# One tuned kernel, three edits: maxima read two PSUM banks at a time, two banks for the value pass, one joined step for the column attention, and gates kept by features

## The chip, the cores and the metric

The kernel runs on one core of one Trainium2 chip. The metric is device time in microseconds (us) for one execution of the whole program, the median of the runs taken. The engines are TensorE (PE; its weight loads are listed as PEld), VectorE (DVE), ScalarE (ACT), GpSimd (POOL) and SyncE (SP, which here only issues DMAs). Matmul results land in PSUM, 8 banks of 512 float32 values per partition; VectorE and ScalarE read them from there.

## The reference, cut to what matters

Eight sequences of 1025 tokens with 64 features pass through a tokeniser and eight layers. Three of the layers are attentions that the change touches:

```python
# L0: differential attention, 16 score heads, gated output
attn = jax.nn.softmax(dots, axis=-1)
attn = attn[:, :, 0] - lam * attn[:, :, 1]
out = (out - mu) * jax.lax.rsqrt(var + LN_EPS) * ln_gamma + ln_beta
...
gates = x @ Wg + bg
out = out * jax.nn.sigmoid(gates)
return out @ Wout + bout
...
# L2: relative attention, 8 heads, a bias by distance
attn = jax.nn.softmax(attn + bias[None], axis=-1)
...
# L3: column attention: softmax over the queries (axis=1)
q = x @ Wq.T; k = x @ Wk.T; v = x @ Wv.T
s = jax.nn.softmax(s, axis=1)
return jnp.einsum('bnm,bmd->bnd', s, v)
...
# L3 again: grouped causal attention with 4 query heads
att = jax.nn.softmax(scores, axis=-1)
```

## The kernel before, in words

The program tokenises all eight sequences once and then loops over them; the loop body runs the eight layers one after the other. A layer is a row of steps. Each step is a block in which the five engines run their own instruction lists and meet through semaphores; at its end stands a barrier of all engines. Tokens are laid out as 9 tiles of 114, or as 3 chunks of 342.

Three layers share one core routine, `stacked_attention`: the differential attention (16 heads), the relative attention (8) and the grouped causal one (4). Heads go in groups of four. A stage is one group of heads and one chunk of queries: 36 units of work where there is no mask. Every stage passes over its scores twice.

- The query-major pass (`query_major`, called A below): one bf16 matmul per unit (L707) puts a 114x342 block of scores, queries on the partitions, into a PSUM bank. VectorE takes its row maximum (L833), then frees the bank by the semaphore `taken`. Three banks (3, 4, 5) take turns, so unit n waits for unit n-3. When a stage is done, its maxima are negated (L810), transposed on TensorE, split into three bf16 parts on POOL and written by DMA into extra rows of q.
- The value pass (`key_major`, called V): the scores again, with keys on the partitions (L727) and the maxima subtracted by the extra rows, in one bf16 matmul. ScalarE raises them (L796) and frees the bank by `raised`. Again three banks (0, 1, 2) take turns. After each four V units, one per head, `weigh` (called W; L743) multiplies the raised blocks of the four units before with the values, four matmuls side by side in float32.

The order on TensorE is written out at build time. In the overlapped part it is A V A V A V A V W, with A running about 68 units ahead of V (`lead`). TensorE runs its list strictly in order, so an A that waits for its bank holds up the V behind it, and the other way round. The first 68 A units have no V beside them, and the last 62 V units have no A. VectorE also carries the `combine` work of each finished stage, eight small operations in the differential core, one after each maximum.

In the differential attention POOL finishes each stage's heads (norm, gamma, beta, and a multiplication with the gates, L683), and VectorE those of the last stage (L844 to L847). The gates come from the head of the layer: nine matmuls by token tiles (L1333) and five sigmoids (L1362). After the core, VectorE copies the transposed heads out of PSUM (L1505) for the output projection.

The column attention's beginning consists of separate steps: `normalise`, `to_features`, `feature_products` for q and k, `token_products` for v, `mask_pad_values`, and then the step with its scores (L2247), maxima, exponentials and sums.

Of the kernel before, what the change touches and what calls it, by code (L numbers as in the profile page):

```python
# [32 lines left out]
def build(nc, A, scratch, out, stop_after=LAST):  # L33
# [30 lines left out]
    with stack:  # L64
# [27 lines left out]
        for name, cols in (("cq", 64), ("ckv", 64), ("lq", 64), ("lqs", 64),  # L92
                           ("lk", 64), ("lks", 64), ("lv", 64), ("lcv", 64), ("gWq", 64), ("gWk", 64), ("gWv", 64), ("fv", 32), ("fo", 64), ("router", 8)):
            W[name] = sb("w_" + name, [64, cols])
# [56 lines left out]
        own_gates = of_late(5714, 256 * NT)[0:PT].rearrange("p (t n) -> p t n", n=256)  # L151
# [11 lines left out]
        def bcast(ap, n):  # L163
# [22 lines left out]
                 (W["gWq"][:, :], A["L3_attn_WqT"]), (W["gWk"][:, :], A["L3_attn_WkT"]), (W["gWv"][:, :], A["L3_attn_WvT"]),  # L186
# [336 lines left out]
        def stacked_attention(nh, d, scr_q, scr_k, shared_keys, width, shared_values, causal, bias, keys_each, pair_buffers, ring_tiles, n_stores, combine, normed_heads=None):  # L523
# [80 lines left out]
            with step("scores_a", "taken", "scores_b", "raised", "summed", "max_ready", "turn_full", "turn_free",  # L604
# [41 lines left out]
                def _(pool):  # L646
# [23 lines left out]
                    for _, _, kind, s in turns:  # L670
# [3 lines left out]
                        elif normed_heads:  # L674
# [3 lines left out]
                            if s < NS - 1:  # L678
# [4 lines left out]
                                finish(nc.gpsimd.tensor_tensor(heads, heads, rows[2], ALU.mult))  # L683

                @block.tensor
                def _(pe):
# [29 lines left out]
                    def key_major(n):  # L716
# [66 lines left out]
                def _(act):  # L783
# [7 lines left out]
                    for n, (s, j, u) in enumerate(units_b):  # L791
# [4 lines left out]
                        nc.scalar.activation(ring(m, u), PS[0:PT, n % 3, 0:CW], ACT.Exp).then_inc(raised, 1)  # L796
# [7 lines left out]
                def _(dve):  # L804
                    link = chain(dve, linked)

                    def negate(s):
                        n_kc = stages[s][1] + 1 if causal else NC
                        dve.wait_ge(taken, first[s + 1])
                        nc.vector.tensor_reduce(neg[:, s % 2, 0:G, :], part[:, s % 2, 0:G, :, 0:n_kc], AX.X, ALU.max, negate=True).then_inc(max_ready, 1)  # L810
# [20 lines left out]
                    for n, (s, u, t, kc) in enumerate(units_a):  # L831
                        dve.wait_ge(scores_a, n + 1)
                        nc.vector.tensor_reduce(part[:, s % 2, row_of(u), t % 3, kc:kc + 1], PS[0:PT, 3 + n % 3, 0:CW], AX.X, ALU.max).then_inc(taken, 1)  # L833
                        if n + 1 == first[s + 1]:
                            negate(s)
                        due[0] = n + 1
# [4 lines left out]
                    if normed_heads:  # L841
                        dve.wait_ge(finished, 5 * (NS - 1) + 1)
# [4 lines left out]
                        link(nc.vector.tensor_tensor(heads, heads, rows[2], ALU.mult))  # L847
# [442 lines left out]
        def differential_head(buffers):  # L1290
# [12 lines left out]
            with step("linked", "variance", "normed", "turned", "x_low", "x_high", "product", "first_part", "rest", "second_part", "second_late",  # L1303
# [5 lines left out]
                def _(pe):  # L1309
# [19 lines left out]
                    for j in range(5):  # L1329
                        if j >= 3:  # L1330
                            pe.wait_ge(valued, j - 2)
                        for t in range(2 * j, min(2 * j + 2, NT)):
                            last = nc.tensor.matmul(PS[0:PT, (20 + j) % 8, 256 * (t % 2):256 * (t % 2) + 256], tile(xT, t), W["aWg"][:, :], start=True, stop=True)  # L1333
                        last.then_inc(product, 1)

                @block.scalar
                def _(act):
# [20 lines left out]
                    for j in range(5):  # L1358
                        t0, t1 = 2 * j, min(2 * j + 2, NT)
                        act.wait_ge(product, 18 + j)  # L1360
                        bank = PS[0:PT, (20 + j) % 8, 0:256 * (t1 - t0)].rearrange("p (t n) -> p t n", n=256)
                        nc.scalar.activation(own_gates[:, t0:t1, :], bank, ACT.Sigmoid).then_inc(gated, 1)  # L1362
# [53 lines left out]
        def differential_attention():  # L1416
# [14 lines left out]
            def operands_of(s):  # L1431
# [3 lines left out]
                return of_stage(s), rstd, gamma, beta, own_gates[:, 3 * c:3 * c + 3, 64 * g:64 * g + 64].rearrange("p t (i n) -> p t i n", i=2)  # L1435
# [28 lines left out]
            with step("turned", "copied", "output", "gathered", "folded_out", "added") as (block, turned, copied, output, gathered, folded_out, added):  # L1464
# [33 lines left out]
                def _(dve):  # L1498
# [717 lines left out]
        def column_attention():  # L2216

            normed()
            x64 = xT[0:64]
            q, k = FA[0:64, 0, :], FA[0:64, 1, :]  # L2220
# [310 lines left out]
```

## Time and profile before

| | |
|---|---|
| median of 3 runs | 8625.09 us (8619.26 to 8633.97) |
| profiled execution | 8615.87 us, of which the span of its instructions 8614.3 us |
| PE busy | 76% of the span, granted clock 0.81 on average |
| DVE busy | 56% |
| ACT busy | 41% |
| POOL busy | 14% |

The profile records one execution. Busy shares are means over stages of very different kinds, so the sections below look at one sequence out of the eight: its differential core stands at 429 to 704 us from the start, its relative core at 901 to 1047, its column attention from 1122, and its grouped core at 1239 to 1306. The granted clock is 0.5 or 1.0 at any moment: TensorE at 1.2 or 2.4 GHz.

### The profile page before, as it was taken

The page shows a single profiled execution, that of the slowest core. Times are in us where ns is not written, and L with a number is a line of the kernel's source. Part 1 is how long each engine was busy: PE and PEld are TensorE (multiplying, and loading weights), DVE is VectorE, ACT ScalarE, POOL GpSimd, SP SyncE. Part 2 cuts the span into 40 slices and gives each one's busy share as a digit, 9 for nine tenths or more (in the row PEclk, how much of TensorE's full clock was granted, in tenths as well). Part 3 has the DMA queues.
Part 4 walks back from the last instruction along what each step waited for, and adds up shares of the span by engine and source line. Part 5 has one row for each costly group of instructions (what it writes and reads, how often), then busy time and mean ns, then how long its engine had stood idle before and what let it go on. Part 6 is the DMA issues. An engine that isn't in the chain of part 4 may idle for free. (4 is left out here: it accounts for less than half of the span.)

```text
span 8614.3 us, 112394 instructions
## 1 busy us (share of the span) xinstructions
PE 6580.7 (76%) x38053; PEld 3398.6 (39%) x38053; DVE 4856.1 (56%) x11496; ACT 3514.4 (41%) x8218; POOL 1175.0 (14%) x1713
## 2 busy tenths in 40 slices
PE   4797876968678786778769786696876978677876
PEld 2243433434434443334434343343443434333443
DVE  2485644856367644666348564485635755367644
ACT  1164422735246342454325452364523625245342
POOL 0011101210022101121011110111101210012101
PEclk9898877978679787788778886798877978689787
DMA  1210012001020001200012001200103000020001
GB/s 49 55 30 1 16 33 67 16 12 25 13 68 16 15 21 33 55 8 16 21 38 59 1 16 33 67 16 1 30 19 67 16 15 21 23 66 9 16 21 35
DMA packets 239836, 245.28 MB, mean 28 GB/s; under 512 B 75228, under 2 KB 184096, under 8 KB 239040
## 3 DMA queue, kind: packets, MB, share of 16 engines
q1 hardware_dynamic: 229984, 221.70, 11.0%
q10 hardware_dynamic: 9216, 15.77, 0.7%
q8 instruction: 318, 5.21, 0.2%
q14 instruction: 318, 2.61, 0.1%
HBM read 158.74 MB, written 77.24 MB: 27 GB/s over the span
## 5 line engine op out<-in xcount | busy, mean ns | idle before, releaser
L833 DVE TENSOR_REDUCE partmax<-PS 114x1 f32<-114x342 f32 x5760 | 2617.5, 505 | 697.5 <-PE PS L707 552.2
L796 ACT ACTIVATE P<-PS 114x342 f32<-114x342 f32 x4192 | 1626.2, 460 | 1279.9 <-PE PS L727 877.6
L707 PE MATMUL PS<-k_pair,q_pair 96*114 96x342 bf16 (+1 forms) x1584 | 614.0, 431 | 353.4 <-PEq L52 202.8
L743 PE MATMUL PS<-P,vv 114*32 114x342 f32 x8384 | 821.8, 467 | 0.0
L796 ACT ACTIVATE gates<-PS 114x342 f32<-114x342 f32 x1424 | 553.3, 461 | 203.6 <-PE PS L727 173.7
L707 PE MATMUL PS<-FB 96*114 96x342 bf16 (+1 forms) x1584 | 539.4, 357 | 13.1 <-DVE partmax L833 11.8
L707 PEld LDWEIGHTS PS<-k_pair,q_pair 96*114 96x114 bf16 (+1 forms) x1584 | 245.2, 156 | 697.3 <-DVE partmax L833 328.6
L727 PE MATMUL PS<-q_pair,k_pair 99*114 99x342 bf16 (+1 forms) x1584 | 500.9, 326 | 0.0
L707 PE MATMUL PS<-tmp 96*114 96x342 bf16 (+1 forms) x1296 | 483.0, 412 | 16.7 <-DVE partmax L833 14.3
L727 PE MATMUL PS<-FB 99*114 99x342 bf16 (+1 forms) x1584 | 461.7, 323 | 8.2 <-ACT P L796 4.1
L727 PE MATMUL PS<-parts 99*114 99x342 bf16 (+1 forms) x1296 | 408.4, 318 | 61.3 <-ACT P L796 44.9
L707 PE MATMUL PS<-parts 96*114 96x342 bf16 (+1 forms) x1296 | 422.0, 331 | 26.5 <-DVE partmax L833 26.5
L727 PE MATMUL PS<-tmp 99*114 99x342 bf16 (+1 forms) x1296 | 411.9, 320 | 3.7 <-ACT P L796 3.7
L1542 PE MATMUL PS<-ident,xn 114*64 114x114 f32 x360 | 76.7, 397 | 436.7 <-DVE xn L1529 436.7
L1534 POOL TENSOR_TENSOR stat<-stat,minus_half 114x9 f32<-114x9 f32 x56 | 100.7, 1798 | 1870.3 <-DVE stat L1525 1870.3
L707 PEld LDWEIGHTS PS<-FB 96*114 96x114 bf16 (+1 forms) x1584 | 216.4, 138 | 305.6 <-DVE partmax L833 281.1
L1020 DVE TENSOR_TENSOR FA<-FA,PS 85x342 f32<-85x342 f32 x384 | 194.7, 507 | 249.8 <-ACT FA L990 237.5
L1912 ACT ACTIVATE FA<-PS 128x684 bf16<-128x684 f32 x384 | 283.7, 741 | 86.1 <-PE PS L1895 65.2
L939 PE MATMUL PS<-xT,gammaT 64*85 64x342 f32 x768 | 276.6, 485 | 49.9 <-POOL FB L999 49.9
L1561 ACT ACTIVATE gammaT<-xT 64x342 f32<-64x342 f32 x120 | 58.4, 487 | 623.5 <-DVE xT L1551 460.1
L707 PEld LDWEIGHTS PS<-tmp 96*114 96x114 bf16 (+1 forms) x1296 | 193.1, 149 | 300.4 <-DVE partmax L833 281.4
L1429 POOL TENSOR_TENSOR stat<-stat,minus_half 114x6 f32<-114x6 f32 x96 | 127.9, 1333 | 1233.1 <-DVE stat L1460 1233.1
(477 smaller groups left out, 11418.5 us busy)
## 6 DMA issues: line engine op xcount, KB each, us to landing
P<-scr_w SPq DMA_DIRECT2D x384, 171.0 KB, 3.3
scr_qa<-parts SPq DMA_DIRECT2D x16, 384.8 KB, 5.7
scr_ka<-P SPq DMA_DIRECT2D x16, 384.8 KB, 6.5
scr_qa<-parts SPq DMA_DIRECT2D x24, 256.5 KB, 8.4
scr_ka<-P SPq DMA_DIRECT2D x24, 256.5 KB, 7.4
q_pair<-scr_qa SPq DMA_DIRECT2D x32, 192.4 KB, 3.9
tmp<-scr_qa SPq DMA_DIRECT2D x32, 192.4 KB, 5.4
scr_qa<-parts SPq DMA_DIRECT2D x8, 769.5 KB, 8.5
```

The costliest lines, as they stand in the source:

```text
L707: last = nc.tensor.matmul(o[:, 0:CW], q[0:rows_a, t // 3, PT * (t % 3):PT * (t % 3) + PT], chunk(k[0:rows_a], kc), start=True, stop=not (m ...
L727: last = nc.tensor.matmul(o[:, 0:CW], tile(k[0:rows_b], j), q[0:rows_b, c, :], start=True, stop=not (masked or biased))
L743: last = nc.tensor.matmul(accumulator(s, u), vv[:, j, 32 * v:32 * v + 32], ring(m, u), start=(j == 0), stop=(j == n_keys(stages[s][1]) - 1))
L796: nc.scalar.activation(ring(m, u), PS[0:PT, n % 3, 0:CW], ACT.Exp).then_inc(raised, 1)
L833: nc.vector.tensor_reduce(part[:, s % 2, row_of(u), t % 3, kc:kc + 1], PS[0:PT, 3 + n % 3, 0:CW], AX.X, ALU.max).then_inc(taken, 1)
L939: nc.tensor.matmul(PS[0:F, bank, 0:CW], w_in[0:64, e, F * j:F * j + F], chunk(xT[0:64], c), start=True, stop=True)
L1020: nc.vector.tensor_tensor(hid(n, j), hid(n, j), other, ALU.mult).then_inc(weighted, 1)
L1429: finish(nc.gpsimd.tensor_tensor(of_heads(2, s), of_heads(1, s), minus_half[:, 0:6], ALU.pow))
L1534: nc.gpsimd.tensor_tensor(stat[:, 0, 0:NT], stat[:, 3, 0:NT], minus_half[:, :], ALU.pow).then_inc(variance, 1)
L1542: last = nc.tensor.transpose(PS[0:64, c, PT * t:PT * t + PT], src[:, 3 * c + t, :], ident[0:PT, 0:PT])
L1561: nc.scalar.activation(chunk(x2[64:128], c), chunk(xT[0:64], c), ACT.Copy).then_inc(x_high, 1)
L1912: nc.scalar.activation(in_ring(sgb, n), PS[:, banks(n), 0:CW], ACT.Sign).then_inc(signed, 1)
```

## The change

Four places change.

1. In `stacked_attention`, A takes four banks (2 to 5) and VectorE reads two neighbouring banks with one instruction, 114x2x342 in and 114x2 out. Each instruction raises `taken` once, so an A that begins a pair waits until the pair before the last has been read, and the second A of a pair waits for nothing. VectorE takes one `combine` operation after each pair.
2. V keeps two banks (0 and 1): unit n waits until unit n-2 has been raised.
3. The gates are computed by features (six matmuls of 128x342 and six sigmoids in place of nine and five) and multiplied into the copy of the transposed heads; the multiplication on POOL, and the one on VectorE for the last stage, go away.
4. The column attention becomes one step: chunks are normalised, transposed and multiplied as they come, q and k come from one joined weight `gWqk` of 128 columns, k is copied by VectorE and q and v by ScalarE, and the clearing of FA's upper half on POOL stands ahead of POOL's part of the normalisation.

```diff
-                        if n >= 3:
-                            pe.wait_ge(taken, n - 2)
+                        if n >= 4 and n % 2 == 0:
+                            pe.wait_ge(taken, n // 2 - 1)
                         q, k, h = operands(s, u)
-                        o = PS[0:PT, 3 + n % 3, :]
+                        o = PS[0:PT, 2 + n % 4, :]
...
-                        if n >= 3:
-                            pe.wait_ge(raised, n - 2)
+                        if n >= 2:
+                            pe.wait_ge(raised, n - 1)
                         q, k, h = operands(s, u)
-                        o = PS[0:PT, n % 3, :]
+                        o = PS[0:PT, n % 2, :]
...
-                        nc.scalar.activation(ring(m, u), PS[0:PT, n % 3, 0:CW], ACT.Exp).then_inc(raised, 1)
+                        nc.scalar.activation(ring(m, u), PS[0:PT, n % 2, 0:CW], ACT.Exp).then_inc(raised, 1)
...
-                    for n, (s, u, t, kc) in enumerate(units_a):
-                        dve.wait_ge(scores_a, n + 1)
-                        nc.vector.tensor_reduce(part[:, s % 2, row_of(u), t % 3, kc:kc + 1], PS[0:PT, 3 + n % 3, 0:CW], AX.X, ALU.max).then_inc(taken, 1)
-                        if n + 1 == first[s + 1]:
+                    for n in range(0, NA, 2):
+                        s, u, t, kc = units_a[n]
+                        apart = NC if causal and stages[s][1] == 0 else 1
+                        place = (s % 2 * G + u) * 3 * NC + t % 3 * NC + kc
+                        dve.wait_ge(scores_a, n + 2)
+                        nc.vector.tensor_reduce(partmax[:, place:place + apart + 1:apart], PS[0:PT, 2 + n % 4:4 + n % 4, 0:CW], AX.X, ALU.max).then_inc(taken, 1)
+                        if n + 2 == first[s + 1]:
                             negate(s)
...
-                                finish(nc.gpsimd.tensor_tensor(heads, heads, rows[2], ALU.mult))
...
-                        nc.vector.tensor_copy(chunk(turned_heads[:, n % 2, :], n // 2), PS[:, n, 0:CW]).then_inc(copied, 1)
+                        gate = chunk(own_gates[:, n % 2, :], n // 2)
+                        nc.vector.tensor_tensor(chunk(turned_heads[:, n % 2, :], n // 2), PS[:, n, 0:CW], gate, ALU.mult).then_inc(copied, 1)
...
+                    turn(pe, xn, normed, turned)
+                    for c in range(NC):
+                        low_landed(pe, c, x_low)
+                        nc.tensor.matmul(PS[:, 3 + c, 0:CW], W["gWqk"][:, :], chunk(xT[0:64], c), start=True, stop=True).then_inc(product, 1)
+                    for t in range(NT):
+                        last = nc.tensor.matmul(O(t), tile(xT[0:64], t), W["gWv"][:, :], start=True, stop=True)
```

The first place to see this is TensorE in the middle of the differential core, one A V A V A V A V W of its list. L707 is A, L727 is V and L743 is W; step_1 is `taken`, step_3 is `raised`. Before:

```order
L707 MATMUL PS<-parts 114x342 [waits step_1]
L727 MATMUL PS<-q_pair,k_pair 114x342 [waits step_3]
L707 MATMUL PS<-parts 114x342 [waits step_1]
L727 MATMUL PS<-q_pair,k_pair 114x342 [waits step_3]
L707 MATMUL PS<-parts 114x342 [waits step_1]
L727 MATMUL PS<-tmp 114x342 [waits step_3]
L707 MATMUL PS<-parts 114x342 [waits step_1]
L727 MATMUL PS<-tmp 114x342 [waits step_3]
L743 MATMUL PS<-P,vv 32x342 [waits step_3]
L743 MATMUL PS<-P,vv 32x342 x3
```

The same place in the changed kernel, where A is L706, V is L726 and W is L742:

```order
L706 MATMUL PS<-tmp 114x342
L726 MATMUL PS<-q_pair,k_pair 114x342 [waits step_3]
L706 MATMUL PS<-tmp 114x342 [waits step_1]
L726 MATMUL PS<-q_pair,k_pair 114x342 [waits step_3]
L706 MATMUL PS<-tmp 114x342
L726 MATMUL PS<-tmp 114x342 [waits step_3]
L706 MATMUL PS<-tmp 114x342 [waits step_1]
L726 MATMUL PS<-tmp 114x342 [waits step_3]
L742 MATMUL PS<-P,vv 32x342 [waits step_3]
L742 MATMUL PS<-P,vv 32x342 x3
```

The order is the same; what moved are the waits. The second and the fourth A now begin a pair. The fourth A's partner is the first A of the next such row, on the other side of W.

The second place is TensorE at the start of the column attention. L473 are the transposes, L389 and L404 the products for q, k and v, L2247 the first scores, and the branches stand at the ends of steps. Before:

```order
L473 MATMUL PS<-ident,xn 64x114 x9
L49 UNCONDITIONAL_BRANCH
L411 UNCONDITIONAL_BRANCH [waits barrier_Pool_Activation_PE_DVE_SP_release]
L389 MATMUL PS<-xT,w_gWq 64x342 x3
L389 MATMUL PS<-xT,w_gWk 64x342 x3
L49 UNCONDITIONAL_BRANCH
L411 UNCONDITIONAL_BRANCH [waits barrier_Pool_Activation_PE_DVE_SP_release]
L404 MATMUL PS<-w_gWv,xT 114x64 x9
L49 UNCONDITIONAL_BRANCH
L2233 UNCONDITIONAL_BRANCH [waits barrier_Pool_Activation_PE_DVE_SP_release]
L2247 MATMUL PS<-FA 114x342
```

After, with L1541 for the transposes, L2233 and L2235 for the products and L2257 for the first scores:

```order
L1541 MATMUL PS<-ident,xn 64x114 [waits step_2]
L1541 MATMUL PS<-ident,xn 64x114 x2
L2233 MATMUL PS<-xT,w_gWqk 128x342 [waits step_4] x3
L2235 MATMUL PS<-w_gWv,xT 114x64 x9
L2257 MATMUL PS<-FA 114x342 [waits step_7,step_8,step_5]
```

The barriers between are gone, three products stand where six did, and the first scores wait for the copies of q and k by semaphores.

## Rows read from the trace of the kernel before

**Rows 1.** Table by stretch: us, then busy time of each engine, granted clock, DMA.

```profile
429.40:458.20 28.80, 28.60 (x71) 11.62 (x70) 28.77 (x70) 0.01 (x1) 4.91 (x6) 0.50 0.49 115
458.20:672.70 214.50, 206.32 (x1496) 102.37 (x1494) 185.65 (x457) 149.29 (x379) 41.63 (x81) 0.97 0.06 16
672.70:703.50 30.80, 27.23 (x207) 10.33 (x199) 5.57 (x19) 24.68 (x67) 8.17 (x14) 1.00 0.01 1
...
931.00:1015.20 84.20, 84.11 (x647) 48.34 (x645) 69.82 (x163) 60.09 (x153) 5.21 (x16) 0.98 0.01 2
```

**Rows 2.** The page's costliest group of instructions, the maxima: busy, mean ns, idle before.

```profile
L833 DVE TENSOR_REDUCE partmax<-PS 114x1 f32<-114x342 f32 x5760 | 2617.5, 505 | 697.5 <-PE PS L707 552.2
```

**Rows 3.** Timeline of one A V A V A V A V W: start, length, engine, line.

```profile
512.99 0.13 PEld L707 LDWEIGHTS PS<-FB 96*114 96x114 bf16 x1 [0.56 <-DVE partmax L833]
...
513.38 1.77 DVE L833 TENSOR_REDUCE partmax<-PS 114x1 f32<-114x342 f32 x4 [0.33 <-PE PS L707]
...
513.53 1.50 ACT L796 ACTIVATE gates<-PS 114x342 f32<-114x342 f32 x4 [0.60 <-PE PS L727]
...
513.95 0.13 PEld L707 LDWEIGHTS PS<-parts 96*114 96x114 bf16 x1 [0.19 <-DVE partmax L833]
...
514.38 0.16 PEld L743 LDWEIGHTS PS<-P,vv 114*32 114x32 f32 x8 [0.21 <-ACT gates L796]
...
515.09 0.13 PEld L707 LDWEIGHTS PS<-parts 96*114 96x114 bf16 x1 [0.56 <-DVE partmax L833]
```

**Rows 4.** Timeline of VectorE, the copy of the maxima in two successive stages.

```profile
488.69 0.26 DVE L819 COPY stat_rows<-PS 12x114 f32<-12x114 f32 x1
...
509.61 0.25 DVE L819 COPY stat_rows<-PS 12x114 f32<-12x114 f32 x1
```

**Rows 5.** Timeline of one V V V V W in the differential core's tail.

```profile
686.35 0.18 PEld L727 LDWEIGHTS PS<-FB 99*114 99x114 bf16 x2 [0.56 <-issue]
...
686.74 1.50 ACT L796 ACTIVATE gates<-PS 114x342 f32<-114x342 f32 x4 [0.40 <-PE PS L727]
687.25 0.13 PEld L727 LDWEIGHTS PS<-parts 99*114 99x114 bf16 x1 [0.57 <-ACT gates L796]
...
687.53 0.16 PEld L743 LDWEIGHTS PS<-P,vv 114*32 114x32 f32 x8 [0.16 <-ACT gates L796]
...
688.25 0.18 PEld L727 LDWEIGHTS PS<-FB 99*114 99x114 bf16 x2 [0.56 <-ACT gates L796]
```

**Rows 6.** Groups by shape: a maximum over two banks in the column attention.

```profile
L2268 DVE TENSOR_REDUCE negmax<-PS 114x1 f32<-114x684 f32 x24 | 20.9, 870 | 80.5 <-PE PS L2251 80.5
```

**Rows 7.** Timeline of one round of eight V and two W, grouped core.

```profile
1290.47 0.18 PEld L727 LDWEIGHTS PS<-q_pair,k_pair 99*114 99x114 bf16 x2 [0.56 <-ACT gates L796]
...
1293.14 0.16 PEld L743 LDWEIGHTS PS<-gates,vv 114*32 114x32 f32 x8 [0.16 <-issue]
...
1294.43 0.18 PEld L727 LDWEIGHTS PS<-q_pair,k_pair 99*114 99x114 bf16 x2 [0.56 <-ACT tmp L796]
```

**Rows 8.** Timeline of the column attention's beginning.

```profile
1122.26 0.76 DVE L451 TENSOR_REDUCE stat<-h 114x9 f32<-114x576 f32 x1 [0.86 <-PEq L52]
...
1132.72 1.80 POOL L430 MEMSET FA<- 64x2052 f32 x1 [5.04 <-POOLq L52]
...
1132.76 3.65 PE L389 MATMUL PS<-xT,w_gWq 64*64 64x342 f32 x6 [1.46 <-PEq L52]
...
1141.04 3.71 PE L404 MATMUL PS<-w_gWv,xT 64*114 64x64 f32 x18 [1.21 <-PEq L52]
...
1147.27 1.45 PE L2247 MATMUL PS<-FA 128*114 128x342 f32 x2 [2.52 <-PEq L52]
```

**Rows 9.** Timeline of the differential layer's head, which is already one joined step.

```profile
388.73 0.76 DVE L1519 TENSOR_REDUCE stat<-h 114x9 f32<-114x576 f32 x1 [34.53 <-PEq L52]
...
396.49 0.93 PE L1318 MATMUL PS<-xT,w_aWqk 64*128 64x342 f32 x1
```

**Rows 10.** Timeline of the same head: SP's last store.

```profile
426.69 1.22 SPq L509 DMA_DIRECT2D scr_ka<-P  x1
```

More of the change, by code:

```diff
@@ L846, in _ @@
                         link(nc.vector.tensor_tensor(heads, heads, rows[1], ALU.add))
-                        link(nc.vector.tensor_tensor(heads, heads, rows[2], ALU.mult))
         def over(ap, n):
@@ L1328, in _ @@
                     pe.wait_ge(rest, 12)
-                    for j in range(5):
+                    for j in range(6):
                         if j >= 3:
                             pe.wait_ge(valued, j - 2)
-                        for t in range(2 * j, min(2 * j + 2, NT)):
-                            last = nc.tensor.matmul(PS[0:PT, (20 + j) % 8, 256 * (t % 2):256 * (t % 2) + 256], tile(xT, t), W["aWg"][:, :], start=True, stop=True)
-                        last.then_inc(product, 1)
+                        half, c = j % 2, j // 2
+                        nc.tensor.matmul(PS[:, (20 + j) % 8, 0:CW], W["aWg"][:, 128 * half:128 * half + 128], chunk(xT, c), start=True, stop=True).then_inc(product, 1)
                 @block.scalar
@@ L1357, in _ @@
                     load_keys(act, buffers, scr_ka, 96, False)
-                    for j in range(5):
-                        t0, t1 = 2 * j, min(2 * j + 2, NT)
+                    for j in range(6):
                         act.wait_ge(product, 18 + j)
-                        bank = PS[0:PT, (20 + j) % 8, 0:256 * (t1 - t0)].rearrange("p (t n) -> p t n", n=256)
-                        nc.scalar.activation(own_gates[:, t0:t1, :], bank, ACT.Sigmoid).then_inc(gated, 1)
+                        nc.scalar.activation(chunk(own_gates[:, j % 2, :], j // 2), PS[:, (20 + j) % 8, 0:CW], ACT.Sigmoid).then_inc(gated, 1)
                 @block.gpsimd
@@ L2259, in _ @@
                     link = chain(dve, linked)
+                    normalise_chunks(dve, link, h[:, :, :], xn[:, :, :], variance, normed, True, 1e-5)
+                    take_low(dve, turned, x_low)
+                    for c in range(NC):
+                        dve.wait_ge(product, c + 1)
+                        nc.vector.tensor_copy(chunk(k[0:64], c), PS[64:128, 3 + c, 0:CW]).then_inc(k_taken, 1)
                     def divide(j):
+                        if j == 0:
+                            dve.wait_ge(valued, 1)
+                        elif j == NT - 1:
+                            dve.wait_ge(valued, 2)
                         dve.wait_ge(raised, j + 1)
@@ L2278, in _ @@
                 def _(act):
+                    for c in range(NC):
+                        act.wait_ge(product, c + 1)
+                        act.wait_ge(k_taken, c + 1)
+                        nc.scalar.activation(chunk(q[0:64], c), PS[0:64, 3 + c, 0:CW], ACT.Copy).then_inc(q_taken, 1)
+                    act.wait_ge(product, NC + 1)
+                    nc.scalar.activation(vv[:, 0:TPB, 0:64], PS[0:PT, 6, :].rearrange("p (t d) -> p t d", d=D), ACT.Copy).then_inc(valued, 1)
+                    act.wait_ge(product, NC + 2)
+                    nc.scalar.activation(vv[:, NT - 1, 0:64], PS[0:PT, 7, 0:D], ACT.Copy, scale=real_row[:, :]).then_inc(valued, 1)
                     for j in range(NT):
```

39 lines of the change are left out of this document (24 added, 15 removed).

## The prediction

> **What bounds the kernel now.** I read the table by stretch first. One sequence takes about 1030 us. In its differential core the overlapped part lasts 214.5 us, the part with V alone 30.8 us, and the part with A alone ahead of them 28.8 us; the overlapped part of the relative core lasts 84.2 us [rows 1]. In the part with A alone the granted clock is 0.50, in the two others it is 0.97 and 1.00 [rows 1]. So three kinds of stretch have to be priced apart.
>
> Next the costliest group: 5760 maxima, 505 ns each, 2617.5 us of VectorE [rows 2]. That looks like the bound, but the timeline of a single A V A V A V A V W says otherwise. It takes 2.10 us from one first A to the next (512.99 to 515.09) and in it VectorE works 1.77 us and ScalarE 1.50 us [rows 3]. Back to back, one maximum starts (1.77 - 0.505) / 3 = 0.42 us after the other, an exponential (1.50 - 0.46) / 3 = 0.35 us after the other. TensorE loses time at one place: the fourth A is loaded at 513.95, 0.06 us after the maximum that frees its bank (513.38 + 0.505), with an idle time of 0.19 us ahead of it [rows 3]. W then takes 0.71 us (514.38 to 515.09). TensorE's list sets the pace, and its waits for banks are what can lengthen it.
>
> A whole stage of nine such rows takes 20.92 us (488.69 to 509.61) [rows 4], 2.0 us more than 9 x 2.10. That excess is the stretch in which the eight `combine` operations stand between the maxima.
>
> Where V is alone, a row of four V and W takes 1.90 us (686.35 to 688.25). The first exponential starts 0.39 us after the first V's load, and the fourth V is loaded 0.51 us after that exponential's start, released by ScalarE: its bank is the first V's. W's load comes 0.28 us later, the next V 0.72 us after it [rows 5].
>
> **Maxima in pairs.** A maximum over two banks takes 0.87 us in the column attention [rows 6]. With the same overlap of 0.08 us as between single ones, a pair occupies VectorE for 0.79 us instead of 0.84: 0.05 us less per pair, 2880 pairs, 150 us of VectorE time in all. But the pair also starts only when its second score block has arrived, and both banks come free only at its end. The new order puts the pairs across W: the fourth A's partner is the next row's first A. So, from the first A's load: 0.39 us to the start of the pair's maximum (512.99 to 513.38), 0.87 us for it, 0.06 us to the release; the fourth A's load is then at 1.32 us, where it was at 0.96. From there to W 0.43 us, and 0.71 us for W [rows 3]: 2.46 us in place of 2.10.
>
> Here the Trainium skill can be weighed ("Perfetto Trace Analysis", section "Optimizing Scalar/DVE Operations"). It gives VectorE an overhead of about 125 ns per operation on PSUM and says that larger operations help where the engine is saturated; where it isn't but makes others wait, breaking operations up may let work finish sooner. By its first half, 2880 x 0.125 = 360 us would go, an estimate, and with the column's gain below the time would be about 8175 us. The rows show 0.05 us per pair and an engine that isn't saturated, which goes with the second half.
>
> **Value pass in two banks.** The third V now needs the first one's exponential. In the overlapped part: first exponential 0.54 us after the first A's load (512.99 to 513.53), the third V's load 0.51 us later at 1.05 [rows 3, 5]; the second exponential runs 0.35 us behind the first, so the fourth V loads at 1.40, W at 1.68, the next row at 2.39. This wait runs beside the pair's, and the longer one decides: 2.46. What is queued behind either is the rest of TensorE's list, and behind that ScalarE and VectorE, which both idle longer.
>
> Where V is alone: third V at 0.39 + 0.51 = 0.90, fourth at 1.25, W at 1.53, next row at 2.25: 0.35 us more than 1.90. In the grouped core a round is eight V and two W and takes 3.96 us, of which the two W take 1.29 us [rows 7]. Two V now need 0.90 us, so the eighth V loads at 3 x 0.90 + 0.35 = 3.05, W at 3.33, the round ends at 4.62: 0.66 us more.
>
> **Sum for the cores, per sequence.** Differential: 432 V units are 108 rows, of which the last 15.5 are without A. The first `combine` comes after 16.5 rows. A mean clock of 0.97 over 214.5 us means some 13 us at half clock, three of these rows, where TensorE itself is slow and the waits are covered: 13 x 0.36 = 4.7 us. The other 76 rows are 8.5 stages, from 20.92 to 9 x 2.46 = 22.1 us: 10.0 us. (VectorE has 18 x 0.79 = 14.2 us of pairs and eight small operations there, so it is covered and `combine` costs nothing more.) Tail 15.5 x 0.35 = 5.4 us. Together 20.1 us. Relative: 38.5 overlapped rows of 2.46 are 94.7 us against 84.2 [rows 1], 10.5 us if the bias matmuls hide in the waits; they now cost 84.2 - 38.5 x 2.10 = 3.4 us, so up to 13.9. Tail again 5.4: 15.9 us. Grouped: 7.75 rounds x 0.66 = 5.1 us. A alone: 68 units take 28.8 us, 0.42 each [rows 1]. At best each pair gains 0.05, 1.7 us per core. At worst a pair of banks goes round in 0.87 + 0.06 + 0.40 + 0.39 = 1.72 us for four units against 1.69 (0.40 being the busy time of a matmul at this clock, 28.6 / 71), and masked units add to it, some 2 us in the grouped core. I take 0.5 us for each core. Sum 20.1 + 15.9 + 5.1 + 1.5 = 42.6 us, times 8: 341 us, with bounds of 290 and 400.
>
> **Column attention.** Now 25.0 us pass from the first reduction to the first scores (1122.26 to 1147.27) [rows 8]. The differential layer's head already has the joined form: first product 7.8 us after the first reduction (388.73 to 396.49) [rows 9]. Then three products with 128 columns in place of the six (3.65 us for three) and v (3.71 us, less 0.2 us of overlap each) [rows 8]: first scores at 7.8 + 3.4 + 3.5 = 14.7 us. The copies of q and k, half a microsecond each, run beside v's products. POOL's clearing takes 1.80 us [rows 8] and stands ahead of its part of the normalisation, which needs six operations of VectorE first, the first alone 0.76 us. Gain 10.3 us; if the clock rises early, the products halve and it is 13.7; if a copy holds the scores up, 9. Times 8: 82 us (72 to 110).
>
> **Gates.** Six matmuls and sigmoids in place of nine and five, while SP is still issuing stores until 427.9 us [rows 10] and the core can't start: nothing. The gated copy reads the same 342 values from PSUM as the plain one: nothing. POOL's and VectorE's dropped multiplications are off the path but for the last stage's, under half a microsecond per sequence: left out.
>
> **Sum.** The profiled execution took 8615.9 us (8614.3 of span and 1.6 around it); 8615.9 + 341 - 82 = 8875 us. The median of the runs lies 9 us above the profiled one, so I forecast 8884 us, 3% slower.
>
> **The rivals.**
>
> *The bank waits stay hidden and it gets faster.* If a pair were read and its banks freed before the fourth A is due, the row would stay at 2.10 us and the stage lose its `combine` excess: 2.0 x 8.5 = 17 us in the differential core, some 3 in the relative one, 10 in the column: 30 x 8 = 240 us, about 8385 us. For it speaks VectorE's load [rows 2]; against it that the pair would have to be over 0.96 - 0.39 - 0.06 = 0.51 us after its start, which is the time of a single maximum. That is the point from which it decides. Chance 0.06.
>
> *Only about half of the waits counts* (rows of 2.28 us, because something in front of the waits takes up slack that I don't see): differential about -1, relative 3.5, tails as above, column -10: 10 x 8 = 80 us, about 8700 us. Against it: every release that I use is a row. Chance 0.11.
>
> *TensorE loses its clock in the V-alone parts.* Now these run at 1.00 with TensorE waiting about 0.6 of every 1.9 us [rows 1, 5], while the part with A alone stays at 0.50 although 28.6 of its 28.8 us count as busy [rows 1]. With longer waits the clock could fall and not come back before the end of the core. At half clock the two W of a grouped round take some 1.1 us more and the chain of V some 0.8: 1.9 x 7.75 x 8 = 118 us, about 9000 us; in the two other tails as well, 1 us a row, about 9250 us. The Trainium skill ("TensorE: Matmul & The Clock Gate", section "A second HAM failure mode: psum-queue depth-cycling") tells of a kernel in which short idles at each turn of the PSUM banks made the clock swing between its two levels; by it this rival would be the likeliest, and the trace so far agrees only in that the clock is low where TensorE is held to VectorE's pace. Chance 0.17, most of it for the grouped core alone.
>
> *The column's joined step gains nothing*, its copies taking the place of the barriers: 8966 us. The head of [rows 9] speaks against it. Chance 0.04.
>
> **How the numbers follow.** My forecast has 0.62. Its own bounds, 290 to 400 us in the cores and 72 to 110 in the column, give 8805 to 8950. The range also takes in the milder form of the clock rival and the column rival, and stops short of the two cases below: 8790 to 9010. A measurement of this kernel can tell about 0.2%, 17 us. Faster: the first rival, 0.06. The same: 0.02, between it and the half-way case. Slower: 0.92.
>
> **What would show it.** In the profile after: rows of 2.4 to 2.5 us in the overlapped parts, with the wait ahead of the fourth A's load put down to VectorE's maximum and longer than 0.5 us; 2.25 us rows with V alone; 22 us stages; a mean of 0.87 us for the maxima; VectorE and ScalarE less busy per row; scores in the column attention some 15 us after its first reduction. I am wrong if a stage takes less than 21 us, if the maxima over two banks take other than 0.87 us, or if the granted clock falls after the A units are done.

## The result, and the profile after

The changed kernel takes 9032.01 us (median of 4 runs, 9020.62 to 9049.34), the kernel before 8622.17 us beside it: a ratio of 1.0476 with an interval of 1.0455 to 1.0496, so 410 us more. That is slower, as forecast, but above the forecast of 8884 us and 22 us above the end of its range. The profiled execution took 9032.93 us, with a span of 9030.9.

The page after, its engines and its costliest group, to be held against [rows 2]:

```profile
PE 6878.0 (76%) x37957; PEld 3389.0 (38%) x37957; DVE 4695.6 (52%) x8624; ACT 3689.3 (41%) x8218; POOL 1130.4 (13%) x1625
...
L835 DVE TENSOR_REDUCE partmax<-PS 114x2 f32<-114x684 f32 x2880 | 2431.8, 867 | 1149.0 <-PE PS L706 962.2
```

VectorE spends 186 us less on the maxima (2617.5 before), at 867 ns a pair, and its idle time ahead of them grows from 697.5 to 1149.0 us, put down to TensorE. TensorE's busy share is 76% in both.

The timeline of one A V A V A V A V W in the differential core, which answers to [rows 3] (L706 is A, L726 V, L742 W):

```profile
542.16 0.13 PEld L706 LDWEIGHTS PS<-FB 96*114 96x114 bf16 x1 [0.56 <-issue]
...
542.55 1.65 DVE L835 TENSOR_REDUCE partmax<-PS 114x2 f32<-114x684 f32 x2 [0.81 <-PE PS L706]
542.70 1.77 ACT L795 ACTIVATE P<-PS 114x342 f32<-114x342 f32 x4 [0.69 <-PE PS L726]
...
543.20 0.13 PEld L726 LDWEIGHTS PS<-parts 99*114 99x114 bf16 x1 [0.42 <-ACT P L795]
...
543.48 0.13 PEld L706 LDWEIGHTS PS<-parts 96*114 96x114 bf16 x1
...
543.91 0.16 PEld L742 LDWEIGHTS PS<-gates,vv 114*32 114x32 f32 x8 [0.23 <-issue]
...
544.62 0.13 PEld L706 LDWEIGHTS PS<-parts 96*114 96x114 bf16 x1 [0.56 <-issue]
```

The row takes 2.46 us (542.16 to 544.62), the figure of the prediction. Both waits are in it: the third V is loaded 1.04 us after the first A, 0.50 us behind the first exponential, and the fourth A at 1.32 us, 0.06 us after the pair's maximum has ended (542.55 + 0.87). Two signs of the prediction are not there: the fourth A's load idles only 0.15 us, not over 0.5, because the third V, ahead of it in the list, has already waited 0.42 us for ScalarE; and ScalarE is not less busy per row but more (1.77 us for 1.50).

The table by stretch, for the first sequence (us, then busy time of PE, PEld, DVE, ACT, POOL, then the granted clock, DMA share, GB/s), beside [rows 1]: differential core with A alone, overlapped, V alone; then the V-alone part of the second sequence's differential core; then of the first sequence's relative and grouped core.

```profile
430.10:461.10 31.00, 27.66 (x71) 9.41 (x70) 28.92 (x37) 1.27 (x1) 4.92 (x6) 0.50 0.51 117
461.10:690.00 228.90, 220.77 (x1484) 101.34 (x1484) 170.97 (x270) 158.43 (x377) 37.31 (x72) 0.98 0.06 15
690.00:732.20 42.20, 37.10 (x209) 12.04 (x208) 6.68 (x23) 26.84 (x68) 7.91 (x13) 0.80 0.01 1
1771.90:1808.80 36.90, 31.18 (x209) 10.60 (x208) 6.69 (x23) 26.86 (x68) 7.93 (x13) 1.00 0.01 2
...
1055.50:1092.40 36.90, 31.18 (x209) 10.59 (x208) 1.44 (x6) 26.88 (x68) 1.31 (x4) 1.00 0.01 1
1315.70:1358.60 42.90, 37.85 (x227) 14.96 (x229) 1.69 (x7) 27.31 (x67) 1.31 (x4) 0.88 0.00 1
```

The same V-alone work takes 36.9 us at a clock of 1.00 and 42.2 us at a mean of 0.80. A cut of the first of these shows where the clock was:

```profile
690.00:692.60 2.60, 2.30 (x15) 0.81 (x14) 1.61 (x7) 1.87 (x6) 0.97 (x1) 1.00 0.02 6
692.60:709.70 17.10, 16.06 (x72) 4.93 (x71) 1.41 (x5) 8.59 (x22) 3.36 (x8) 0.50 0.01 1
709.70:732.20 22.50, 18.75 (x127) 6.30 (x123) 3.66 (x12) 16.39 (x41) 3.58 (x5) 1.00 0.00 1
```

For 17.1 us TensorE ran at 1.2 GHz, then came back. Inside, a V V V V W takes 3.18 us (loads of the first V at 697.09 and 700.27), and 2.24 us at full clock (725.63 to 727.87).

I cut both traces at the first and last maximum and the first and last exponential of every core, took means over the eight sequences, and put the forecast's terms beside them (us per sequence; in brackets the time at half clock in the stretch):

| term | before | after | measured | forecast |
|---|---|---|---|---|
| differential, overlapped | 212.5 (8.9) | 229.0 (9.2) | +16.6 | +14.7 |
| differential, V alone | 30.8 (0) | 39.9 (9.8) | +9.1 | +5.4 |
| relative, overlapped | 84.2 (3.3) | 95.0 (2.2) | +10.8 | +10.5 |
| relative, V alone | 31.6 (0) | 36.9 (0) | +5.3 | +5.4 |
| grouped, overlapped and V alone | 36.8 (3.7) | 49.6 (18.8) | +12.8 | +5.1 |
| A alone, three cores | 90.6 (81.2) | 94.7 (94.7) | +4.1 | +1.5 |
| outside the cores | 543.1 | 536.4 | -6.7 | -10.3 |

Eight times the sum is +416 us, against 417 between the two profiled executions and 259 in the forecast.

### The profile page after: what moved, and what is told of

It reads as the page before. It is cut to its first block and busy times, and to the rows that moved or that the text cites. A ratio compares the mean times of both kernels' runs of the same rounds, so it can differ in the third digit from the quotient of the medians.

```text
span 9030.9 us, 108378 instructions
## 1 busy us (share of the span) xinstructions
PE 6878.0 (76%) x37957; PEld 3389.0 (38%) x37957; DVE 4695.6 (52%) x8624; ACT 3689.3 (41%) x8218; POOL 1130.4 (13%) x1625
## 5 line engine op out<-in xcount | busy, mean ns | idle before, releaser
L835 DVE TENSOR_REDUCE partmax<-PS 114x2 f32<-114x684 f32 x2880 | 2431.8, 867 | 1149.0 <-PE PS L706 962.2
L795 ACT ACTIVATE P<-PS 114x342 f32<-114x342 f32 x4192 | 1755.1, 455 | 1502.4 <-PE PS L726 956.8
L706 PE MATMUL PS<-k_pair,q_pair 96*114 96x342 bf16 (+1 forms) x1584 | 594.9, 435 | 387.9 <-PEq L52 213.7
L742 PE MATMUL PS<-P,vv 114*32 114x342 f32 x8384 | 843.0, 479 | 0.0
L795 ACT ACTIVATE gates<-PS 114x342 f32<-114x342 f32 x1424 | 594.7, 455 | 258.4 <-PE PS L726 185.2
L706 PE MATMUL PS<-FB 96*114 96x342 bf16 (+1 forms) x1584 | 538.7, 360 | 7.8 <-DVE partmax L835 3.0
L726 PE MATMUL PS<-parts 99*114 99x342 bf16 (+1 forms) x1296 | 441.2, 345 | 125.0 <-ACT P L795 68.1
L726 PE MATMUL PS<-q_pair,k_pair 99*114 99x342 bf16 (+1 forms) x1584 | 511.9, 333 | 16.0 <-ACT P L795 10.1
L726 PE MATMUL PS<-FB 99*114 99x342 bf16 (+1 forms) x1584 | 477.7, 335 | 26.5 <-ACT P L795 10.2
L706 PE MATMUL PS<-tmp 96*114 96x342 bf16 (+1 forms) x1296 | 473.1, 411 | 22.7 <-DVE partmax L835 17.7
L706 PEld LDWEIGHTS PS<-k_pair,q_pair 96*114 96x114 bf16 (+1 forms) x1584 | 225.3, 169 | 702.7 <-issue 315.5
L726 PE MATMUL PS<-tmp 99*114 99x342 bf16 (+1 forms) x1296 | 438.9, 339 | 53.7 <-ACT P L795 7.1
L1541 PE MATMUL PS<-ident,xn 114*64 114x114 f32 x432 | 92.1, 397 | 502.1 <-DVE xn L1528 502.1
L706 PE MATMUL PS<-parts 96*114 96x342 bf16 (+1 forms) x1296 | 423.5, 333 | 0.0
L706 PEld LDWEIGHTS PS<-FB 96*114 96x114 bf16 (+1 forms) x1584 | 214.8, 142 | 280.3 <-issue 162.4
L726 PEld LDWEIGHTS PS<-parts 99*114 99x114 bf16 (+1 forms) x1296 | 167.1, 129 | 377.9 <-ACT P L795 278.2
```

The lines of the kernel that those rows point to most:

```text
L706: last = nc.tensor.matmul(o[:, 0:CW], q[0:rows_a, t // 3, PT * (t % 3):PT * (t % 3) + PT], chunk(k[0:rows_a], kc), start=True, stop=not (m ...
L726: last = nc.tensor.matmul(o[:, 0:CW], tile(k[0:rows_b], j), q[0:rows_b, c, :], start=True, stop=not (masked or biased))
L742: last = nc.tensor.matmul(accumulator(s, u), vv[:, j, 32 * v:32 * v + 32], ring(m, u), start=(j == 0), stop=(j == n_keys(stages[s][1]) - 1))
L795: nc.scalar.activation(ring(m, u), PS[0:PT, n % 2, 0:CW], ACT.Exp).then_inc(raised, 1)
L835: nc.vector.tensor_reduce(partmax[:, place:place + apart + 1:apart], PS[0:PT, 2 + n % 4:4 + n % 4, 0:CW], AX.X, ALU.max).then_inc(taken, 1)
L1541: last = nc.tensor.transpose(PS[0:64, c, PT * t:PT * t + PT], src[:, 3 * c + t, :], ident[0:PT, 0:PT])
```

## The experiments

Theory 1: with V in two banks and pairs that stand across W, TensorE waits longer for banks, and these waits, where V is alone, also let its clock fall. Its rivals: the pairs by themselves are the cost; the clock falls for a reason that has nothing to do with the waits; A's banks, not V's, decide. All ratios are against the kernel before, run on the same chip.

**1. Column step and gates alone.** The changed kernel without its edits to `stacked_attention`, but for the dropped multiplications.

> Only the joined column step and the gates by features; the three cores keep three banks for A, three for V and single maxima. By the accounting of the two traces, the stretches outside the cores became 54 us shorter in sum (eight times 6.6 us around the column attention, almost nothing elsewhere). Theory 1 (cores and column are independent): 8622 - 54 = 8568 us, between 8550 and 8585, and the three cores as long as before. Rival (the column step is worth its forecast 82 us, and the slower cores took part of it back by leaving TensorE's clock in another state): 8540 us.

Measured: 8547.35 us, ratio 0.9926 (0.9914 to 0.9938), some 62 us gained: small, but beyond the interval. Every stretch of the cores, averaged over the sequences, is within 0.3 us of before. The part is a gain by itself, and nearer to theory 1's 54 us than to the rival's 82. The column step takes as long here as in the changed kernel (15.7 us from its first reduction to its first scores, and as much behind them to 0.1 us), so the slower cores took nothing of it back. Its size is taken up below.

**2. The cores alone.** The opposite: only the edits to A, V and their banks.

> Only the cores change: maxima in pairs out of four banks, two banks for V; column attention and gates as before. Theory 1: all three kinds of stretch of the cores are as long as in the changed kernel, 8622 + 470 = 9090 us (9070 to 9110), with the granted clock at one half for about 10 us of the differential core's V-alone part and 14 us of the grouped one's. Rival (part of the clock loss comes from the gates or from the column step, which stand ahead of the differential and the grouped core): the tails keep the full clock more often and the time is 9030 us or less.

Measured: 9103.62 us, ratio 1.0586 (1.0569 to 1.0603). The V-alone parts have 11.1, 0 and 14.9 us at half clock, as in the changed kernel. So the column step and the gates have no part in the clock loss. By its ratio the cores lose 505 us, a little more than the 448 to 488 of theory 1, and the loss of 410 us is this less what the rest gains, to within some 30 us.

**3. V in two banks, and nothing else.**

```
-                        if n >= 3:
-                            pe.wait_ge(raised, n - 2)
+                        if n >= 2:
+                            pe.wait_ge(raised, n - 1)
...
-                        o = PS[0:PT, n % 3, :]
+                        o = PS[0:PT, n % 2, :]
```

> The kernel before with one edit: V takes two banks instead of three; A keeps three banks and single maxima. Theory 1 (V's wait and the pairs' wait run side by side, and each alone is enough): an overlapped row takes 2.39 us (before 2.10, changed 2.46), a V-alone row 2.25, the V-alone parts lose the clock as in the changed kernel; in sum about 8622 + 8 x (12 + 8 + 9 + 5 + 12) = 8990 us (8950 to 9030). Rival (the pairs that straddle W are what lengthens the overlapped part): its rows stay near 2.10, only the V-alone parts get longer, 8622 + 8 x 26.6 = 8835 us.

Measured: 9034.68 us, ratio 1.0492 (1.0477 to 1.0508): this one edit costs as much as the whole change. One overlapped row, A and V at L707 and L727:

```profile
540.29 0.13 PEld L707 LDWEIGHTS PS<-parts 96*114 96x114 bf16 x1 [0.56 <-DVE partmax L833]
...
541.34 0.13 PEld L727 LDWEIGHTS PS<-parts 99*114 99x114 bf16 x1 [0.42 <-ACT P L796]
...
541.68 0.13 PEld L727 LDWEIGHTS PS<-parts 99*114 99x114 bf16 x1 [0.17 <-ACT P L796]
...
541.97 0.16 PEld L743 LDWEIGHTS PS<-P,vv 114*32 114x32 f32 x8 [0.16 <-issue]
...
542.68 0.13 PEld L707 LDWEIGHTS PS<-parts 96*114 96x114 bf16 x1 [0.56 <-DVE partmax L833]
```

2.39 us, third V at 1.05, fourth at 1.39: the second wait of the prediction, to the hundredth. Without any pair the overlapped parts grow by 15.8 and 8.5 us. The V-alone parts lose the clock here too, and in this kernel in two relative cores out of eight as well. The rival that the pairs by themselves are the cost falls, though they do cost something, as experiment 4 shows. My figure was low: 427 us more than the kernel beside it, where I had 368 and at most 408. The overlapped differential part grew by 15.8 us per sequence and not by 12, and the V-alone parts by 29 and not by 26.

**4. The freed bank to A, still single maxima.** As experiment 3, with `PS[0:PT, 2 + n % 4, :]` for A and `taken` waited for one unit later.

> As the kernel with V in two banks, and A gets the bank that V gave up: four banks, still one maximum at a time. Theory 1 (in these rows V's second bank decides, and A has slack): the same time as with three banks for A within 0.3%, rows of 2.39 us. Rival (with three banks A still holds TensorE up at its fourth unit, which idles 0.19 us there): rows of about 2.25 us, and 8622 + 8 x (6 + 4 + 26.6) = 8910 us or less.

Measured: 8945.2 us, ratio 1.0397 (1.0382 to 1.0412), 89 us under experiment 3. Neither text had it: rows stay at 2.38 us (540.99 to 543.37), so V's bank decides there, but the A-alone parts lose 0.4, 2.0 and 1.1 us and the overlapped differential part 3.2 us. A fourth bank is worth something, then. I take it to be where a mask, a bias or a `combine` makes the maxima uneven, but no run shows that alone: the relative A-alone part also has 14.9 us at half clock in place of 27.1. And against experiment 2, which differs by the pairs alone, it is 158 us faster: on the same four banks, reading in pairs costs 7.7 us per sequence with A alone, 7.7 in the two long overlapped parts and some 4 elsewhere.

**5. Pairs that don't stand across W.** The changed kernel with `READY` 27 in place of 26, so that A runs one unit further ahead.

> The changed kernel with A one unit further ahead of V (READY 27 in place of 26), so that both units of a pair fall between the same two W. Nothing else moves by more than a unit. Theory 1 (across W the pair ends 0.07 us after V's own wait, and that is all it costs): rows of 2.39 in place of 2.46 us, the overlapped parts 3 to 5 us shorter in the differential core and 2.3 in the relative one, 9032 - 8 x 6 = 8985 us (8970 to 9000). Rival (a pair holds two banks for 0.87 us wherever it stands): rows stay at 2.46 us and the time at 9032.

Measured: 9065.49 us, ratio 1.0507 (1.0491 to 1.0523): a miss, not faster but if anything slower. The rows do get shorter, to 2.40 us (541.42 to 543.82), and the overlapped relative part loses 2.6 us. But the overlapped differential part has 33.1 us at half clock in place of 9.2 and is 3.7 us longer. Its worst case:

```profile
1547.00:1790.50 243.50, 233.46 (x1482) 108.25 (x1482) 174.76 (x268) 154.63 (x375) 37.30 (x72) 0.87 0.06 14
```

Why the clock falls in these rows, whose waits are no longer than in those of 2.46 us, no run settles.

**6. The waits filled.** The changed kernel with matmuls into the idle banks 2 and 3 whose results nobody reads, three per row, only where V is alone.

```
+                        if a == NA and v < NV and v % G in (1, 2):
+                            fill(v, 3 - v % G)
```

> The changed kernel with matmuls whose results nobody reads, of V's own operands into the idle banks 2 and 3: two after the second and one after the third V of a row of four, only where V is alone. They fill the wait for V's bank. Theory 1 (TensorE's waits in these parts are what lets its clock fall, and the fall is what made the tails longer than 36.9 us): the clock stays at full, tails of 36.9 us in the differential and 36.5 in the grouped core, 9032 - 8 x (3.0 + 7.2) = 8950 us (8930 to 8970). Rival (the clock falls for another reason, or the tails are long for another one): no stretch gets shorter, and three matmuls of 0.15 us a row cost up to 0.45 x 15.5 x 24 = 170 us: 9032 to 9200.

Measured: 8968.87 us, ratio 1.0404 (1.0387 to 1.0422), 63 us under the changed kernel although it does more. The V-alone parts of the first differential and grouped core:

```profile
689.40:726.80 37.40, 35.89 (x260) 16.06 (x260) 6.65 (x22) 26.81 (x67) 7.63 (x13) 1.00 0.01 2
1312.00:1351.70 39.70, 36.62 (x282) 18.37 (x281) 1.75 (x6) 25.84 (x64) 0.75 (x3) 1.00 0.00 1
```

The clock stays at 1.00, and all eight sequences have these two lengths. So with the waits filled the clock does not fall, and the rival is out. The waits alone are not enough, though: the relative core of the changed kernel has them too and keeps its clock. The filling itself costs 0.5 us in a differential or relative core (37.4 against 36.9). The grouped part is 3.2 us longer than expected though its clock is full: that is a size of its own, below.

**7. Six banks for V where it is alone.** A's four banks are idle by then.

```
+            alone = next(v for v in range(NV) if lead(v) >= NA)
...
-                        o = PS[0:PT, n % 2, :]
+                        o = PS[0:PT, bank_b(n), :]
```

> The changed kernel, but where V is alone it takes the four banks of A as well: six in all. Theory 1 (the tails are bound by the wait for one of two banks): the wait goes, a row is bound by ScalarE's four exponentials or TensorE's 8 matmuls, some 1.5 us, tails of 25 us in place of 39.9, 36.9 and 43.7, and the clock stays at full: 9032 - 8 x 45 = 8670 us (8640 to 8720). Rival (another wait in the tail, on the ring of raised blocks or on W, comes next): rows stay at 1.9 us or more, tails of 31 us, 8820 us or more.

Measured: 8694.71 us, ratio 1.0075 (1.0059 to 1.009). V-alone parts of 26.0, 25.6 and 25.4 us with no time at half clock: 44 us less per sequence. The wait for banks is what bound these parts.

**8. The same in the kernel before, with the column step and the gates.** Three banks each while A and V overlap, six for V alone; POOL's clearing in the column attention waits for the normalisation.

> The kernel before with the joined column step and the gates by features (8547 us by the run of these alone), with six banks for V where it is alone, and with POOL's clearing in the column attention moved behind the normalisation. Theory 1: rows of 1.5 in place of 1.90 us where V is alone, 15.5 x 0.4 = 6.2 us for each of 24 cores, 149 us; the clearing, beside which a small operation of VectorE took 1.01 in place of 0.17 us, gives back 0.8 x 8 = 7 us: 8547 - 156 = 8391 us (8370 to 8430). Rival (rows with V alone are held up by W, not by banks): 8540 us.

Measured: 8384.35 us, ratio 0.9719 (0.9706 to 0.9733), 2.8% faster than the kernel before. The V-alone part of the first differential core, and one V V V V W in it (V at L735; to be held against [rows 5]):

```profile
675.60:701.00 25.40, 24.86 (x208) 10.61 (x208) 5.51 (x18) 23.89 (x66) 7.06 (x12) 1.00 0.01 2
```

```profile
691.62 0.18 PEld L735 LDWEIGHTS PS<-FB 99*114 99x114 bf16 x2 [0.56 <-ACT P L804]
...
693.06 0.18 PEld L735 LDWEIGHTS PS<-FB 99*114 99x114 bf16 x2 [0.56 <-ACT P L804]
```

1.44 us, with ScalarE busy 23.9 and TensorE 24.9 of 25.4 us. The exponentials follow each other without a gap there, and four of them at the 0.35 us of the prediction are 1.4 us; whether they or TensorE's list is the bound is not separated. By ratio the kernel is 178 us faster than that of experiment 1, and the shorter V-alone parts are 141 us of it by the traces.

**9 and 10. Six banks for A where it is alone, with single maxima and in pairs.** Both on top of experiment 8; the second reads two banks at a time there, and only there.

```
+            early = lead(0) // 2 * 2
+
+            def bank_a(n):
+                return (n - early) % 6 if n < early else 3 + (n - early) % 3
+
+            reads = [(n, 2) for n in range(0, early, 2)]
+            reads += [(n, 1) for n in range(early, NA)]
```

> The kernel with six banks for V where it is alone (8384 us), and the same for A: where A is alone, ahead of the first V, it takes all six banks, one maximum at a time as before. Theory 1 (with three banks a bias or mask matmul holds the maxima up, as the run with four single banks showed): the A-alone parts get shorter by 0.4, 1.9 and 1.4 us in the differential, relative and grouped core, 8384 - 8 x 3.7 = 8354 us. Rival (VectorE alone sets the pace there, 0.42 us a maximum): no change, 8384.

> As the kernel with six banks for A where it is alone, and VectorE reads two banks at a time there, and only there: three pairs of banks go round, so A never waits for a pair that has just begun. Theory 1 (a pair occupies VectorE for 0.79 in place of 0.84 us, and only its late release costs): 34 pairs save 0.05 us each, 1.7 us per core, 41 us in all below the kernel with single maxima, 8310 us. Rival 1 (there TensorE at half its clock, 0.40 us a unit, is as slow as VectorE): pairs bring under 10 us. Rival 2 (pairs cost by themselves, as the difference of 158 us between pairs and single maxima on the same four banks could mean): 8384 or more.

Measured: 8359.68 us, ratio 0.9708 (0.9695 to 0.9721), and 8315.01 us, ratio 0.9658 (0.9644 to 0.9671). The first step, by ratio, is not more than the measurement can tell from experiment 8 (0.9719); in the traces the A-alone parts are 1.2, 3.0 and 0.4 us shorter. The second is 45 us under the first, where 41 were expected. The A-alone part of the first differential core, with 34 pairs:

```profile
430.20:457.60 27.40, 27.00 (x73) 9.65 (x72) 27.29 (x37) 1.27 (x1) 4.92 (x6) 0.50 0.56 124
```

It was 31.0 us in the changed kernel with pairs on four banks, also at half clock. So pairs pay where VectorE sets the pace and a third pair of banks is free; both rivals fall. This is the fastest version found, 3.4% under the kernel before. Six banks do not always keep the clock: one of the eight differential V-alone parts in experiment 9 and three in experiment 10 begin with 6.8 us at half clock and take 28.5 us in place of 25.5.

## Why the prediction was wrong

**The rows were right, to the hundredth.** Row of 2.46 us; pair of 0.87 us; V's wait alone at 2.39 us (experiment 3); V-alone row of 2.24 us for 2.25; V-alone parts of 36.9 us where the clock held, +6.1 and +5.3 us for 5.4. The rival of hidden waits and that of half the waits are both out. The change did end where TensorE waits for banks, and the 186 us that VectorE saved went into its idle time.

**The step that failed** is the term for the parts with V alone, the tails: "Tail 15.5 x 0.35 = 5.4 us" in the differential core, and "7.75 rounds x 0.66 = 5.1 us" in the grouped one. It took a clock of 1.00 for granted and gave the clock rival 0.17. The clock fell in all eight grouped cores and in five of the eight differential ones, which is the last of the prediction's own signs of being wrong. At half clock the row grows from 2.24 to 3.18 us. The mean differential tail lies 3.0 us above the 36.9 of an undisturbed one, the grouped one 4.0 us above the 39.7 of experiment 6: 7.0 x 8 = 56 us of the 158 that the forecast missed by. The rival had the first place right, the grouped core, and named the other tails, but not the price: it put 118 us on the grouped core alone, where the clock cost some 32 there and 24 in the differential core. That its 9000 us lie near the 9032 measured is luck, since other terms missed by about 100 us. The Trainium skill ("TensorE: Matmul & The Clock Gate", section "A second HAM failure mode: psum-queue depth-cycling"), which the prediction weighed and set below the sum, tells of a kernel in which cycling through PSUM banks makes TensorE idle briefly between groups of matmuls, so that its clock swings between the two levels. This trace agrees, with 9.8 and 14.1 us per sequence at 1.2 GHz where there was none before, but not everywhere: the relative core's tail has the same rows and waits and kept its clock in all eight sequences of the changed kernel. What decides between them stays open.

**The same term was also too small at full clock in the grouped core.** The prediction measured one round without masks and used it for all. The loads of W at the head of successive rounds after:

```profile
1324.61 0.20 PEld L742 LDWEIGHTS PS<-gates,vv 114*32 114x32 f32 x8 [0.30 <-issue]
...
1330.89 0.20 PEld L742 LDWEIGHTS PS<-tmp,vv 114*32 114x32 f32 x8 [0.20 <-issue]
...
1337.38 0.16 PEld L742 LDWEIGHTS PS<-P,vv 114*32 114x32 f32 x8 [0.16 <-issue]
...
1342.09 0.16 PEld L742 LDWEIGHTS PS<-gates,vv 114*32 114x32 f32 x8 [0.16 <-issue]
```

An unmasked round at full clock takes 4.71 us (1337.38 to 1342.09; forecast 4.62). A masked one takes 6.28 us (1324.61 to 1330.89) at a mean clock of 0.77, and 4.97 at full clock in experiment 6 (1318.68 to 1323.65), where it took 4.01 before (1281.16 to 1285.17): 0.96 us more, not 0.66. There the exponentials now wait up to 0.20 us for the mask's matmul, and before they followed each other without a gap, so I take it that this matmul now stands in the chain from bank to bank. The seven rounds of a tail grow by 6.1 us at full clock (28.5 before, 34.6 in experiment 6), where 7 x 0.66 is 4.6. Some 2 us more stand ahead of the first of them, where A and V still overlap and where the forecast has no term. Together it is 3.6 us per sequence, 29 us.

**A alone** was taken at 0.5 us per core, between bounds of -1.7 and about +2. It came out at the worse bound: 72 units in 31.0 us are 1.72 us for four, the figure of that bound to the hundredth. In the differential core, at half clock before and after, the figure fits the bound, in which the pair, the release and two matmuls follow each other without overlap, and this costs 0.9 us. The other two cores lose 1.6 and 1.7 us, and there the clock has a part that no run separates: all of these stretches are at half clock now, where some 9 us per sequence were not before. 2.6 x 8 = 21 us.

**The overlapped differential part** was 1.9 us longer per sequence (15 us in all); its stages take 22.36 us (copies of the maxima at 493.70 and 516.06) for the 22.1 forecast, so `combine` is covered nearly, but not quite.

**The column step** gained 6.6 us in place of 10.3, 29 us in all. Its beginning after, beside [rows 8]:

```profile
1165.47 1.80 POOL L2269 MEMSET FA<- 64x2052 f32 x1 [57.05 <-DMA h<-out]
1165.51 0.76 DVE L1518 TENSOR_REDUCE stat<-h 114x9 f32<-114x576 f32 x1 [0.89 <-PEq L52]
1166.30 1.01 DVE L1519 TENSOR_SCALAR stat<-stat 114x9 f32<-114x9 f32 x1
...
1174.13 0.50 PEld L2233 LDWEIGHTS PS<-xT,w_gWqk 64*128 64x128 f32 x2 [0.34 <-issue]
...
1181.24 1.49 PE L2257 MATMUL PS<-FA 128*114 128x342 f32 x2
```

First scores 15.7 us after the first reduction, forecast 14.7. Nine tenths of a microsecond of that is an edit that I had costed at nothing, POOL's clearing ahead of the normalisation: VectorE's small operation beside it takes 1.01 us, before 0.17, and ends as the clearing ends (1167.31 and 1167.27). In experiment 8, with the clearing behind, it takes 0.17 us again and the scores come at 14.82 us:

```profile
1111.96 0.17 DVE L1525 TENSOR_SCALAR stat<-stat 114x9 f32<-114x9 f32 x1
```

The Trainium skill ("SBUF — State Buffer", section "Who interferes with whom") says that VectorE and GpSimd share one pair of ports, that the first to start holds it for its whole instruction, and that a tensor_scalar can be caught in this while a reduction can't. The trace agrees: the reduction beside the same clearing keeps its 0.76 us. Two microseconds more lie behind the first scores: from there the step now takes 58.9 us (mean of the eight sequences), of which 38.0 at half clock; before, 56.9 and 32.2. I take the clock to be the cause, but no run holds it fixed. In the first sequence:

```profile
1181.20:1240.00 58.80, 45.08 (x167) 31.25 (x167) 12.94 (x36) 10.60 (x21) 0.00 (x0) 0.67 0.00 1
```

The same stretch took 55.5 us at 0.75 before. **Gates**: nothing that shows, as forecast; the stretch before each differential core and the one behind it changed by 0.7 us at most.

Together: 56 + 29 + 21 + 15 + 29 us, and 7 us in the three small terms, make 157 of the 158 us by which the sum of 8875 was short.

## What to carry to other kernels

Before an engine's instructions are merged to save its overhead, look at who waits for what they free: here 0.05 us of VectorE per pair was bought with banks that came free 0.36 us later (the fourth A at 1.32 us of its row, before at 0.96), and the bank for it was taken from the stream that needed it most. The same pairs gained 45 us once they stood only where VectorE sets the pace, and with banks to spare; and banks that an ended stream leaves idle were worth some 140 us to the other one. Where an edit lengthens TensorE's waits, price the stretch at both of its clocks and give that case a chance that fits the number of such stretches.

## What the runs showed of the hardware

- A V-alone row costs 2.24 us at 2.4 GHz and 3.18 us at 1.2 GHz, and each microsecond at the lower clock made a differential tail 0.31 us longer (42.2 us with 17.1 at half clock, 36.9 with none). Three matmuls a row that compute nothing cost 0.5 us in a differential or relative tail and kept the clock at 1.00 in all 24 tails.
- In the changed kernel the V-alone parts lost the clock in some cores and kept it in others (grouped eight of eight, differential five, relative none); with V in two banks and single maxima two relative ones lost it as well. A single profiled stretch that keeps it proves little.
- A clearing of 1.80 us on POOL held a 0.17 us operation of VectorE until it was over.
